# Four constant products in front of TensorE's waits in three linear attentions and a ternary feed-forward

### Which function is being tuned?

```python
x = x + _L1_attn_ref(_layernorm(x), ...)   # linear "flow" attention, 16 heads of 8
x = x + _L1_ffn_ref(_layernorm(x), ...)    # ternary weights, int8 activations, 128 -> 512 -> 128
x = x + _L2_attn_ref(_layernorm(x), ...)   # relu attention:
#   q, k = rope(rmsnorm(q)), rope(rmsnorm(k));  qf, kf = relu(q), relu(k)
#   vk = einsum('bhlp,bhld->bhpd', [v, 1], kf);  res = einsum('bhpd,bhld->bhlp', vk, qf)
#   out = rmsnorm((res[..., :-1] / (res[..., -1:] + eps)) @ Wout.T + bout) * gout
x = x + _L3_attn_ref(_layernorm(x), ...)   # block attention:
#   q = softmax(q) * e**-0.5;  k = exp(k);  context = exclusive cumsum over blocks of 64 of k^T v
#   out = (q @ context / max(q . cumsum(k), 1e-3)) @ proj_w.T + proj_b
```

### What does the change do?

A helper issues four bf16 products of 128 x 128 by 128 x 512 with constant operands into a PSUM bank that holds nothing needed; no later instruction reads them. It is called before the semaphore waits of seven blocks of products in each pair of the flow attention, five in the relu and the block attention each, and three in the ternary feed-forward: 20 calls a pair, 80 calls and 320 products in all. It is not called before the flow attention's products of tokens, the relu attention's kv products, the block attention's kv products and transposes of q, or the feed-forward's transposes of hq.

```diff
+def keep_warm(pe, C, bank):
+
+    for _ in range(4):
+        pe.matmul(C.ps[:, bank, :], C.identb[:, :], C.lay[:, 0, 0, 0:PAIR], start=True, stop=True)
...
@@ flow attention (the same two at the head of the relu and the block attention)
                     if m >= 2:
                         pe.wait_ge(sem(m - 2)("added"), 1)
+                    keep_warm(pe, C, B + 3)
                     for t in range(PT):
                         pe.wait_ge(S("xn_ready"), t + 1)
...
+                    keep_warm(pe, C, B + 3)
                     pe.wait_ge(C.sem("biases_split"), 1)
                     pe.wait_ge(S("hT_ready"), 1)
...
+                    keep_warm(pe, C, B + 3)
                     pe.wait_ge(S("scaled"), 1)
...
+                    keep_warm(pe, C, B + 3)
                     pe.wait_ge(S("comp_ready"), 1)
...
+                    keep_warm(pe, C, B + 1)
                     pe.wait_ge(S("qT_ready"), 1)
                     pe.wait_ge(S("kv_ready"), 1)
...
+                    keep_warm(pe, C, B + 2)
                     pe.wait_ge(S("att_ready"), 1)
...
                     pe.matmul(ps[:, B + 2, :], pick[:, :], bcast(out_parts[:, :], 1, [96, PT, D]), start=True, stop=False)
+                    keep_warm(pe, C, B + 3)
                     pe.wait_ge(S("attT_ready"), 1)
...
@@ relu attention, after its first two
+                    keep_warm(pe, C, B + 2)
                     pe.wait_ge(S("kv_ready"), 2)
...
+                    keep_warm(pe, C, B + 2)
                     for t in range(PT):
                         pe.wait_ge(S("att_ready"), t // 2 + 1)
...
+                    keep_warm(pe, C, B)
                     pe.wait_ge(S("attT_ready"), 1)
...
@@ block attention, after its first two
+                    keep_warm(pe, C, B0 + 1)
                     pe.wait_ge(S("qT_ready"), 1)
...
+                    keep_warm(pe, C, B0 + 3)
                     for t in range(PT):
                         pe.wait_ge(S("att_ready"), t // 2 + 1)
...
+                    keep_warm(pe, C, B0 + 1)
                     pe.wait_ge(S("attT_ready"), 1)
...
```

### What does the profiler show before the change?

One profiled execution on the slowest core, in us unless ns is written; L12 is line 12 of the kernel. 1 busy time (PEld: TensorE's weight loads), 2 busy tenths in 40 slices (PEclk: granted clock), 3 DMA queues, 4 the chain that ended last, 5 costly groups with the idle time before them and its releaser, 6 DMA issues. The chain is left out here.

```text
span 2050.3 us, 32838 instructions
## 1 busy us (share of the span) xinstructions
PE 1534.7 (75%) x11714; PEld 952.8 (46%) x11714; DVE 1216.3 (59%) x4109; ACT 968.5 (47%) x2082; POOL 380.6 (19%) x403
## 2 busy tenths in 40 slices
PE   2899787983584556999545679999993995558984
PEld 1456433542463443555223435666663784333542
DVE  4666645874434555666666558677765224546877
ACT  1355326764221224554362248777771441116765
POOL 3220002101575003220002000000001565002100
PEclk9999998995797777999756679999996996659996
DMA  4101001201363003110001000000001662011100
GB/s 122 17 17 17 2 6 26 33 1 31 106 163 68 8 0 67 17 17 2 17 0 53 1 11 6 11 7 6 6 1 60 189 201 64 8 25 25 25 1 21
DMA packets 48881, 74.93 MB, mean 37 GB/s; under 512 B 6736, under 2 KB 37968, under 8 KB 48208
## 3 DMA queue, kind: packets, MB, share of 16 engines
q1 hardware_dynamic: 36848, 35.32, 7.5%
q0 software_dynamic: 10144, 35.93, 6.4%
q10 hardware_dynamic: 1728, 1.57, 0.6%
HBM read 51.04 MB, written 9.18 MB: 29 GB/s over the span
## 5 line engine op out<-in xcount | busy, mean ns | idle before, releaser
L507 DVE TENSOR_REDUCE maxs<-ps 128x4 f32<-128x1024 f32 x192 | 234.9, 1224 | 120.4 <-PE ps L733 119.5
L613 ACT ACTIVATE L_xattn_probs<-ps 128x1024 f32<-128x1024 f32 x192 | 196.8, 1025 | 106.8 <-PE ps L766 101.5
L3096 ACT ACTIVATE wide_pr<-wide_sc,wide_nm 128x256 f32<-128x256 f32 x256 | 127.0, 497 | 12.7 <-DVE wide_nm L3031 12.1
L880 PE MATMUL ps<-L_xattn_parts,lay 128*128 128x512 bf16 x288 | 91.5, 408 | 19.7 <-ACT L_xattn_parts L690 19.2
L782 PE MATMUL ps<-L_xattn_probs,values 128*32 128x256 f32 x1536 | 102.8, 385 | 0.0
L3003 DVE CUSTOM_DVE_ANT_0 wide_sc<-ps,wide_mask 128x256 f32<-128x256 f32 x256 | 93.8, 419 | 9.6 <-PE ps L3120 8.6
L378 POOL TENSOR_TENSOR L_xattn_rest<-L_xattn_full,L_xattn_parts 128x512 f32<-128x512 f32 x24 | 27.8, 1158 | 373.3 <-ACT L_xattn_parts L690 339.3
L3026 DVE COPY wide_prT<-ps 128x512 f32<-128x512 f32 x64 | 44.3, 692 | 81.3 <-PE ps L3133 81.2
L1205 POOL DMA_INDIRECT moe_xs<-normed,moe_table x92 | 86.9, 945 | 28.0 <-issue 28.0
L733 PE MATMUL ps<-keys,L_xattn_qs 64*128 64x256 bf16 x768 | 75.5, 275 | 11.0 <-DVE maxs L507 10.0
L766 PE MATMUL ps<-L_xattn_qs,keys 64*128 64x256 bf16 x768 | 74.4, 271 | 7.5 <-ACT L_xattn_probs L613 7.3
(11 more groups left out here) (596 smaller groups left out, 3770.9 us busy)
## 6 DMA issues: line engine op xcount, KB each, us to landing
keys<-L_xattn_parts SPq DMA_DIRECT2D x126, 64.0 KB
expert_out<-moe_y SPq DMA_DIRECT2D x46, 128.0 KB, 2.0
keys<-L_attn_parts SPq DMA_DIRECT2D x42, 64.0 KB
weights<-in_packed_L_xattn SPq DMA_DIRECT2D x2, 1316.0 KB, 7.4
normed<-moe_xn SPq DMA_DIRECT2D x2, 1024.0 KB, 4.8
wide_mask<-in_mask SPq DMA_DIRECT2D x8, 256.0 KB, 2.8
const<-in_packed_const SPq DMA_DIRECT2D x1, 1741.5 KB, 7.4
moe_xs<-normed,moe_table POOLq DMA_INDIRECT x92, 3.5
```

The source lines that it names most:

```text
L507: v.tensor_reduce(nm, ps[:, BANK_M:BANK_M + 2, :].rearrange("p j (t n) -> p j t n", t=2), AX.X, ALU.max, negate=True).then_inc(S("m_used"), 1)
L613: a.activation(probs[:, s % RING, :, :, :].rearrange("p j t n -> p j (t n)"), ps[:, BANK_P:BANK_P + 2, :], ACT.Exp, scale=HD ** -0.5)\
L880: mm = pe.matmul(ps[:, lay_bank(gp), :], C.lay[:, 0, part, gp * P:(gp + 1) * P], parts[:, 0, part, :], start=part == 0, stop=part == 2)
L3096: ins = a.activation(pr[:, s % 3, j, qt, :], sc[:, s % 2, j, qt, :], ACT.Exp, bias=nm[:, s % 2, n:n + 1], accum_out=sums[:, s % 2, n:n + 1])
```

### How fast was the old version?

| what | value |
|---|---|
| median of 3 runs | 2053.46 us (2052.96 to 2058.98) |
| profiled execution, time and span | 2052.12 us, 2050.3 us |
| granted TensorE clock, mean of the span | 0.858 |
| TensorE products busy | 1534.7 us (75%) |
| VectorE busy | 1216.3 us (59%) |
| ScalarE busy | 968.5 us (47%) |
| GpSimd busy | 380.6 us (19%) |
| granted clock in 200 to 400 / 1000 to 1200 us | 0.93 / 0.60 |

### Faster or slower?

The kernel now needs 0.78% more time.

The changed kernel takes 2070.3 us, median of 4 runs (2068.93 to 2072.71), against 2053.21 us (2052.75 to 2058.98): ratio 1.0078, 95% interval 1.0057 to 1.0098. That is 17 us more. It was predicted at 2070 us.

What follows compares the result with a forecast made beforehand. No engine is full in the four stages; a TensorE delay reaches a stage's end unless it falls into a wait. 2053.5 + 18 - 6 + 3 + 3 = about 2071 us, stated as 2070 us, range 2045 to 2090 us.

Steps and rivals of the forecast that it cites:

- A group is 1.0 us at clock 1.00 and 2.0 us at 0.50.: Any group of four added products: at most 1.3 us by the nearest row, estimated lower as ends overlap.
- Relu attention +18 us: 6 us a pair exposed, less 1.5 us by the clock.: Relu attention, TensorE already dense around its groups: 4.5 us lost a pair, for four pairs +18 us.
- Flow attention -6 us: the groups in long waits are free and shorten the cold stretches.: Flow attention: three groups in long waits free, the other four about 1 us each; stage put at -6 us.
- Feed-forward +3 us, half hidden behind ScalarE: Ternary feed-forward: stays at the low clock, its groups half hidden behind ScalarE; +3 us.
- Block attention +3 us: Block attention: idle time before two of its five groups, but clock mostly low; +3 us.
- The faster alternative that was weighed: Flow and block attention: clock held at 1.00, some 35 us back against 20 us exposed, 2038 us; faster by over 0.3%: 0.24.

### Why the prediction of 2070 us was right in its sum and not in its terms

**Main cause, shown.** The added groups of four products occupy TensorE, which works in order, and most stand before waits that are over, or nearly, when TensorE comes to them. With only the 64 groups of this kind the kernel took 2074.25 us (1.0092 of the kernel before, which took 2054.29 us beside these two), with only the 16 that have idle time behind them 2054.76 us (1.0003). In a steady pair of the relu attention five groups occupy 5.16 us; 0.89 us was waited for before as well, and the higher clock gives back 1.21 us on the products between them, so this stretch grew by 3.06 us. Over the kernel the loss is 17 us (2070.3 for 2053.2).

**"A group is 1.0 us at clock 1.00 and 2.0 us at 0.50."** Too long: 0.86 and 1.70 us. The row that it came from divides busy time by the number of products, and gives 0.32 us for one of 128x512. It holds the end of the last product of each block, which only overlaps with what follows, and some products at half clock. Back to back at full clock they start 0.22 us apart.

**"Relu attention +18 us: 6 us a pair exposed, less 1.5 us by the clock."** The mechanism was right, the size was not: this stage grew by 7.2 us. Per pair 4.27 us were exposed (5.16 less 0.89) and 1.21 us came back. The first group, in front of the attention products, was priced at 1.3 us and cost 0.81 (1.70 less 0.89); groups two and three were priced at 1.5 and 1.2 us, and took 0.87 and 0.86 us, as the clock had risen by then. Outside this stretch the pair became shorter by 0.4 us (12.84 us before, 12.43 after, from the output projection to the next kv products). And there are three steps from one pair's kv products to the next pair's, not four: they grew by 3.0, 2.7 and 1.8 us, and what lies before the first and behind the last did not grow (+0.1 and -0.4 us). This term was 2.5 times too big.

**"Flow attention -6 us: the groups in long waits are free and shorten the cold stretches."** Wrong in sign: this stage grew by 4.5 us. Free they are: alone they left it at 122.0 us (122.4 before). But they do not shorten the cold stretches by anything that counts: the group stands at the head of a 5.5 us wait, 4.62 us of idle time remain, and the eight products behind it (of the scaled tokens) still take 3.78 us in three of the changed kernel's four pairs. What remained was the price of the four exposed groups: without the three free ones the stage took 127.1 us, with them 126.9. When the same waits were filled with 8 to 20 products and the exposed groups left out, those eight products took 1.99 us and the stage 116.7 us. A faster clock was worth something here, but not at those eight products, behind which VectorE and ScalarE set the pace in all pairs but the last; and four products did not buy it.

**"Feed-forward +3 us, half hidden behind ScalarE"**: +4.8 us. It did not stay at the low clock either (0.50 rose to 0.63), and still a steady pair took 17.05 us for 16.20.

**"Block attention +3 us"**: -0.6 us. Two of its five groups did stand in waits: the one before xn in 3.6 to 4.0 us of idle time, the one before att in 1.2 to 1.3 us, where its 1.7 us made the way from the xn to the att transposes only 0.1 to 0.4 us longer. But the clock did not stay mostly low: it rose from 0.60 to 0.78, and the 32 products of the qkv projection are busy for 11.8 us where they took 19.7 us. That this pays for the exposed groups is a reading of the trace; with the xn groups left out the stage took 102.8 us.

**The faster alternative that was weighed** (clock at 1.00 through most of flow and block attention, 35 us given back, 2038 us) failed at the waits of the flow attention, where idle stretches of over 4 us remained and the mean clock reached 0.82. With these waits filled it reached 0.89, and the whole kernel gained 5 us (2048.94 us).

So the sum came out of one term 10.8 us too high (relu attention), one 10.5 us too low (flow attention), and two smaller misses, 1.8 us too low and 3.6 us too high. The direction rests on the exposed groups, which the runs confirm; the closeness of the sum is luck. With eight products in each of the 80 groups the kernel took 2104.72 us: the second four cost about 33 us after 17 us for the first. That fits the same account: the short waits are covered and the clock has mostly risen by then, so that in the relu attention 0.9 us of 4.4 us a pair came back.

Open: in the profiles with the exposed groups, the stretch between the end of the relu attention and the start of the block attention, which the change doesn't touch, is 2.9 us longer (537.7 us before, 540.6 after), and not in the one with idle-time groups alone (536.9 us). The untouched stretch between the flow attention and the feed-forward is 1.8 us shorter (230.7 us before, 228.9 after). The cause of neither is known.

### What carries over to other kernels?

Filler products on an in-order engine are free only where idle time remains behind them; check this wait by wait in the steady state, since a wait in the program need not be a wait in the trace. Being free is not yet a gain: here 0.9 us of filler in a wait of 5.5 us changed nothing, and filling the three long waits of that stage gave 5.7 us. Even then, look for who waits for the products behind the filler: eight products that ran 1.8 us faster moved nothing where the next step waited for another engine. A higher mean clock is no gain in itself; it rose in the slower kernels (0.858 to 0.873, and 0.888 with groups of eight at 2104.72 us).

### What did the runs show of the hardware beyond what was expected?

The clock can still fall after work has resumed: with the groups in idle time alone, TensorE was idle for 4.62 us until 693.45 us at a clock of 1.00, and fell to 0.50 while the scaled products ran:

```profile
693.00:694.00 1.00, 0.55 (x3) 0.50 (x4) 0.96 (x3) 0.00 (x0) 0.00 (x0) 1.00 0.00 0
694.00:695.00 1.00, 1.00 (x4) 0.86 (x3) 0.89 (x4) 0.00 (x0) 0.00 (x0) 0.58 0.00 0
695.00:696.00 1.00, 1.00 (x4) 0.74 (x3) 0.91 (x3) 0.00 (x0) 0.00 (x0) 0.50 0.00 0
```

So the clock in the window in which a wait ends does not tell at which clock the products behind it will run. The Trainium skill, page "TensorE: Matmul & The Clock Gate", section "HAM oscillation — how this bites in real kernels", describes products that start cold after each long wait. This trace agrees in part: the clock was at 0.50 for the later ones of these eight products, but at 1.00 for the first ones, and fell within about a microsecond after the wait had ended. Nor did equal waits end alike: with groups of eight, TensorE was idle for 3.76 us before the scaled products of three pairs in a row, and these took 1.99, 2.83 and 3.78 us.
